# One pipeline over both attentions: twelve units in fourteen steps, and the output bias moved from TensorE to GpSimd

### What is the reference?

```python
x = x + tanh(g_xattn[0]) * scan_layer(ctx, layernorm(x))
x = x + tanh(g_ffn[0])   * experts(layernorm(x))
# attention 1: 32 heads of 8, keys and values from ctx
q = rope(layernorm(x) @ Wq);  k, v = split(ctx @ Wkv);  k = rope(k)
attn = softmax(q k^T / sqrt(8)) v
x = x + tanh(g_xattn[1]) * (attn @ Wout + bout)
# attention 2: 16 heads of 16, one chosen head's key and value per token, causal
h = layernorm(x)
best = argmax(h @ W_gate.T);  q, k, v = split(h @ W_qkv.T)
k_shared = k[best];  v_shared = v[best] * softmax(h @ W_gate.T)[best]
x = x + tanh(g_ffn[1]) * (softmax(causal(q k_shared^T / 4)) v_shared)
```

### What was edited?

Both attentions become one sequence of twelve units in steps 2 to 15, with one set of semaphores. `maxima_at` says in which slot each unit's maxima are made, `prob_of` which unit's exponentials a step holds, `turn_at` when a unit's maxima are turned. The maxima of unit 8 (batch 0 of attention 2) are made in step 9, beside the exponentials of unit 7. Step 10 has the maxima of unit 9 and no exponentials; steps 11 to 14 have the exponentials of units 8 to 11. The first half's projection goes from step 8 to step 7, through bank 7. The second half's layers stand in steps 11 and 12, beside exponentials of attention 2. Some PSUM copies go from VectorE to ScalarE. The bias `bout` is no longer added in PSUM by a matmul of one row: GpSimd scales it by the gate and adds it to the residual `x` beforehand.

```diff
+        maxima_at = {(v, i): range(16 * v + 2 * i, 16 * v + 2 * i + 2) for v in range(LAG, UNITS) for i in range(8)}
+        for v, s, i0, counts in ((8, 9, 4, (4,) * 4), (9, 10, 0, (2,) * 8), (10, 12, 3, (4,) * 4),
+                                 (11, 13, 0, (6, 4, 4, 2))):
+            for c in range(len(counts)):
+                n = 16 * v + sum(counts[:c])
+                maxima_at[s, i0 + c] = range(n, n + counts[c])
+        prob_of = {s: s - LAG for s in range(LAG, UNITS + LAG)}
+        prob_of.update({11: 8, 12: 9, 13: 10, 14: 11})
+        turn_at = {(v + 1, 1): v for v in range(1, UNITS)}
+        turn_at.update({(10, 4): 8, (11, 1): 9, (12, 7): 10, (13, 6): 11})
+        STEPS = range(LAG, 16)
...
+        def side_place(s, i):
+            return (0, 8 * (s - 8) + i - 1) if s < 11 else (1, 8 * (s - 11) + i)
...
-            store_q2(0)
-            for b in range(2):
-                sp.wait_ge(S("lt1"), 8 * (b + RING + 1))
-                load_q2(b)
-            load_m2(0)
-            store_q2(1)
-            for b in range(2, B):
-                sp.wait_ge(S("lt1"), 8 * (b + RING + 1))
-                load_q2(b)
-            for b in range(1, B):
-                load_m2(b)
+            for half in range(2):
+                store_q2(half)
+                for b in (2 * half, 2 * half + 1):
+                    sp.wait_ge(S("lt"), 8 * (b + RING + 1))
+                    load_q2(b)
+                for b in (2 * half, 2 * half + 1):
+                    load_m2(b)
...
                     for k in range(2):
-                        pe.matmul(dst, xnT[:, k, P * t:P * t + P], wout[:, k, :], start=(k == 0), stop=False)
-                    m = pe.matmul(dst, onesr[:, :], bout[:, :], start=False, stop=True)
+                        m = pe.matmul(dst, xnT[:, k, P * t:P * t + P], wout[:, k, :], start=(k == 0), stop=(k == 1))
...
+            for s in STEPS:
+                now = prob_of.get(s)
+                for i in range(8):
+                    turns = maxima_at.get((s, i), ())
+                    ahead = len(turns) if (s, i) == (13, 0) else (len(turns) + 1) // 2
+                    for n in turns[:ahead]:
+                        maxima(n)
+                    if (s, i) in turn_at:
+                        turn_maxima(s, turn_at[s, i])
+                    if now is not None:
+                        n = 8 * now + i
+                        if i == 0:
+                            pe.wait_ge(S(f"m_slot{now % RING}"), m_loaded(now))
+                        if n >= 2:
+                            pe.wait_ge(S("prob"), n - 1)
...
+                        m.then_inc(S("lt"), 1)
+                    for n in turns[ahead:]:
+                        maxima(n)
+                    if value_at(s, i) is not None:
+                        weighed_values(value_at(s, i))
+                    if i in (2, 4) and s - 1 in prob_of:
+                        turn_values(s, prob_of[s - 1], i // 2 - 1)
+                    side(s, i)
...
+            def add_bias(half):
+                pool.wait_ge(S("xn2"), 4 * half + 4)
+                for t in range(4 * half, 4 * half + 4):
+                    m = pool.tensor_tensor(x[:, t, :], x[:, t, :], bout[:, :], ALU.add)
+                m.then_inc(S("bias_added"), 1)
+
+            pool.wait_ge(S("ld_bout"), 16)
+            link(pool.tensor_scalar(bout[:, :], bout[:, :], tg[:, 1:2], 0.0, ALU.mult, ALU.add))
+            add_bias(0)
             rotate(pool, link, 0, 1)
```

The order of the side work in the new `side` of TensorE, cut to its places:

```diff
+                if (s, i) in ((6, 6), (10, 5)):
+                    pe.wait_ge(S("o_norm"), 8 * (half_at(s) + 1))
+                    turn_half(half_at(s), 0, 7, None, "a_turned")
...
+                if (s, i) == (7, 6):
+                    project(0, 0, 7)
+                if (s, i) == (7, 7):
+                    project(0, 1, 7)
+                if (s, i) == (10, 7):
+                    for c in range(2):
+                        project(1, c, c)
+                if p == 2:
...
+                    for k in range(2):
+                        turn_half(half, k, k, "xn3", "n3_turned")
+                if p == 3:
+                    pe.wait_ge(S(f"n3_out{half}"), 2)
+                    gate_logits(half, 1)
+                    q2_half(half, 0, 0)
+                if p == 4:
+                    pe.wait_ge(S("gl_read"), half + 1)
+                    q2_half(half, 1, 1)
+                if p == 5:
+                    for n in range(2):
+                        pe.wait_ge(S("q2_read"), 2 * half + n + 1)
+                        keys_values(4 * half + n, n)
+                if p == 6:
+                    for n in range(2):
+                        pe.wait_ge(S("kv_read"), 4 * half + n + 1)
+                        keys_values(4 * half + n + 2, n)
+                if p == 9:
+                    pe.wait_ge(S("kv_read"), 4 * half + 4)
+                    turn_keys(half, 0)
```

More of the change, by code:

```diff
@@ L239, in half_of, with m_loaded, value_at, half_at @@
             return u // 2 % 2
-        def m_loaded(tag, u):
-            return 48 * (u // RING + 1 if tag == "1" else UNITS // RING + 1)
+        def m_loaded(u):
+            return 48 * (u // RING + 1)
         ctx_jobs_of = {2: (0,), 3: (1,), 4: (2, 3), 5: (4, 5), 6: (6, 7), 7: (8, 9)}
         unit_after = {1: 2, 2: 3, 4: 4, 5: 5, 7: 6, 8: 7}
+        maxima_at = {(v, i): range(16 * v + 2 * i, 16 * v + 2 * i + 2) for v in range(LAG, UNITS) for i in range(8)}
[9 more added lines that the diff above has]
+        STEPS = range(LAG, 16)
+        def value_at(s, i):
+            if i == 0:
+                return 4 * prob_of[s - 1] + 3 if s - 1 in prob_of else None
+            return 4 * prob_of[s] + i // 2 - 1 if i % 2 == 0 and s in prob_of else None
+        def half_at(s):
+            return 0 if s < 8 else 1
+        def side_place(s, i):
+            return (0, 8 * (s - 8) + i - 1) if s < 11 else (1, 8 * (s - 11) + i)
         def y_bank(q):
@@ L648, in down, with maxima @@
                     m.then_inc(S("down"), 1)
-            def some_maxima(tag, maxima, s, i, jj, at=0):
-                n = 16 * s + 2 * i + jj
+            def maxima(n):
+                u, i, jj = n // 16, n % 16 // 2, n % 2
+                if n % 16 == 0:
+                    (ready1(u) if u < UNITS else ready2(u - UNITS))
                 if n >= 2:
-                    pe.wait_ge(S("max" + tag), n - 1)
-                maxima(s, i, jj, at).then_inc(S("logit" + tag), 1)
+                    pe.wait_ge(S("max"), n - 1)
+                (maxima1(u, i, jj) if u < UNITS else maxima2(u - UNITS, i, jj)).then_inc(S("logit"), 1)
             def ready1(u):
@@ L737, in _ @@
             pe.wait_ge(S("ld_heads"), 32)
[L739 to L795, removed]
@@ new lines, in weighed_values @@
+            def weighed_values(G):
+                u = G // 4
+                pe.wait_ge(S("prob"), 2 * G + 2)
+                if G:
+                    pe.wait_ge(S("o_copied"), G)
+                for kt in range(2):
+                    q0 = P * kt if u >= UNITS else 0
+                    for j in range(4):
+                        v = values1(G, kt, j) if u < UNITS else va2[:, 2 * (u - UNITS) + kt, :]
+                        m = pe.matmul(psum[32 * j:32 * j + 32, 6, q0:256], v,
+                                      Pb[2 * (G % 2) + kt][:, (256 - q0) * j:(256 - q0) * (j + 1)],
+                                      start=(kt == 0), stop=(kt == 1), skip_group_check=True,
+                                      tile_position=(0, 32 * j))
+                m.then_inc(S("o_sum"), 1)
@@ new lines, in turn_values @@
+            def turn_values(s, u, qt):
+                pe.wait_ge(S("o_copied"), 4 * u + 4)
+                pe.wait_ge(S("m_copied"), {9: 8, 10: 8 + qt, 12: 10, 13: 11, 14: 12, 15: 12}.get(s, s))
+                if u or qt:
+                    pe.wait_ge(S("o_norm"), 2 * u + qt)
+                for g in range(4):
+                    m = pe.transpose(psum[:, 7, P * g:P * g + P], osb[:, u % 2, 256 * g + P * qt:256 * g + P * qt + P],
+                                     ident[:, :])
+                m.then_inc(S("o_turned"), 1)
@@ new lines, in turn_maxima @@
+            def turn_maxima(s, u):
+                if s == LAG:
+                    pe.wait_ge(S("x2"), 4)
+                elif s == LAG + 1:
+                    pe.wait_ge(S("q_out"), 8)
+                else:
+                    pe.wait_ge(S("o_norm"), {10: 15, 11: 16, 12: 18, 13: 20}.get(s, 2 * (s - LAG - 1)))
+                if s == 7:
+                    pe.wait_ge(S("a_out0"), 2)
+                if s == 8:
+                    pe.wait_ge(S("x3"), 2)
+                if s == 11:
+                    pe.wait_ge(S("a_out1"), 2)
+                turn_m(u, 7)
@@ L832, in turn_keys, with side @@
                 m.then_inc(S("ks_turned"), 1)
[L834 to L845, removed]
-                    pe.wait_ge(S("a_out0"), 2)
+            def side(s, i):
+                half, p = side_place(s, i)
```

(220 more changed lines are left out.)

167 lines of the change are left out of this document (28 added, 139 removed).

### What does the profiler show before the change?

The page is one execution under the profiler, slowest core; times in us unless marked ns, Lnnn a source line. Parts: engine busy times, 40 slices in busy tenths (PEclk is TensorE's granted clock), DMA queues, the critical chain, the costliest instruction groups (busy, mean ns, idle before and its releaser), DMA issues. The chain is left out here.

```text
span 540.1 us, 7899 instructions
## 1 busy us (share of the span) xinstructions
PE 478.4 (89%) x2816; PEld 287.8 (53%) x2824; DVE 370.1 (69%) x667; ACT 270.8 (50%) x517; POOL 195.4 (36%) x224
## 2 busy tenths in 40 slices
PE   4369999899999999999999899989897796899995
PEld 1023367468667766867654555555544363445432
DVE  3797768996999898647877778773455579355212
ACT  3978966465555562422075666754444020344442
POOL 3345917999589547054335311101020030110100
PEclk9659979999999999999999999999899898699998
DMA  9818521554262157866761554300058007600001
GB/s 249 226 56 285 158 79 39 148 157 130 66 211 91 59 145 251 223 128 150 167 82 47 136 100 81 58 4 2 1 116 120 0 4 152 82 1 3 23 21 39
DMA packets 63570, 55.23 MB, mean 102 GB/s; under 512 B 6318, under 2 KB 52128, under 8 KB 63392
## 3 DMA queue, kind: packets, MB, share of 16 engines
q1 hardware_dynamic: 62668, 54.71, 40.9%
q10 hardware_dynamic: 864, 0.03, 0.1%
HBM read 45.35 MB, written 9.08 MB: 101 GB/s over the span
## 5 line engine op out<-in xcount | busy, mean ns | idle before, releaser
L1679 DVE TENSOR_REDUCE mx<-psum 128x2 f32<-128x512 f32 (+1 forms) x192 | 117.3, 643 | 56.0 <-PE psum L951 33.2
L1314 ACT ACTIVATE area<-psum 128x1024 f32<-128x1024 f32 x96 | 90.4, 952 | 73.0 <-PE psum L965 39.2
L1427 POOL TENSOR_TENSOR area<-area 128x1024 f32<-128x1024 f32 x31 | 74.0, 2391 | 45.8 <-DVE psum L1596 25.6
L626 PE MATMUL psum<-xnT,area 128*128 128x256 f32 x352 | 81.8, 380 | 1.1 <-DVE area L1729 1.1
L626 PEld LDWEIGHTS psum<-xnT,area 128*128 128x128 f32 x352 | 65.5, 190 | 17.1 <-issue 7.7
L1596 DVE TENSOR_TENSOR_SCAN psum<-psum,area 128x1024 f32<-128x1024 f32 x32 | 73.3, 2290 | 1.6 <-POOL area L1427 0.9
L536 PE MATMUL psum<-heads_w,ident 128*128 128x512 f32 x128 | 63.4, 618 | 6.1 <-DVE heads_w L1601 6.1
L1495 POOL TENSOR_SCALAR mr<-mx 128x32 f32<-128x32 f32 x12 | 2.9, 242 | 170.9 <-issue 102.7
L664 PE MATMUL psum<-area 72*128 72x256 bf16 x256 | 47.0, 273 | 6.7 <-issue 2.3
L1126 ACT ACTIVATE psum<-area,negA 128x255 f32<-128x255 f32 x128 | 52.9, 460 | 0.0
L644 PE MATMUL psum<-area 128*128 128x256 f32 x176 | 42.4, 380 | 0.5 <-DVE area L1731 0.5
(11 more groups left out here) (235 smaller groups left out, 720.0 us busy)
## 6 DMA issues: line engine op xcount, KB each, us to landing
area<-bcd SPq DMA_DIRECT2D x64, 256.0 KB, 3.5
kd<-parts SPq DMA_DIRECT2D x18, 256.0 KB, 3.9
area<-kd SPq DMA_DIRECT2D x8, 576.0 KB
area<-qd SPq DMA_DIRECT2D x24, 192.0 KB
area<-q2d SPq DMA_DIRECT2D x8, 384.0 KB
area<-twd SPq DMA_DIRECT2D x14, 128.0 KB, 3.4
qd<-parts SPq DMA_DIRECT2D x12, 128.0 KB, 4.3
q2d<-parts SPq DMA_DIRECT2D x12, 128.0 KB
```

Of the source, the lines that this page charges most:

```text
L626: m = pe.matmul(psum[:, 6 + g % 2, L * n:L * n + L], gate_up_w[:, 4 * f + 2 * n + k, :], xnT[:, k, L * q:L * q + L], start=(k == 0), stop= ...
L1314: act.activation(Pb[2 * (g % 2) + kt][:, 0:2 * w2n].rearrange("p (a b) -> p a b", a=2), psum[:, 2 + 2 * kt:4 + 2 * kt, 0:w2n], ACT.Exp, sc ...
L1427: pool.tensor_tensor(dBu[i % 2], w[i // PAIRS].unsqueeze(1).to_broadcast([P, 2, 2, L]), Bs[i % BCR].unsqueeze(2).to_broadcast([P, 2, 2, L] ...
L1679: v.tensor_reduce(mx[:, s % 2, qt, h:h + 2], psum[:, at + jj, 0:2 * n].rearrange("p (j k) -> p j k", j=2), AX.X, ALU.max).then_inc(S("max" ...
```

### How fast was the old version?

| | |
|---|---|
| median of the runs | 545.04 us |
| the profiled execution's own time | 541.91 us |
| its span in the profile | 540.1 us |
| PE busy | 478.4 us (89%) |
| DVE, ACT, POOL busy | 370.1, 270.8, 195.4 us |
| mean granted TensorE clock | 0.946 |

### Faster or slower?

New time over old: 0.9673, so faster.

| | before | after |
|---|---|---|
| median of the runs beside each other | 545.65 us (4 runs) | 527.3 us (525.37 to 531.93, 4 runs) |
| ratio to before, 95% interval | | 0.9673 (0.960 to 0.9746) |
| the profiled execution's own time | 541.91 us | 528.99 us |
| its span | 540.1 us | 527.2 us |
| PE busy | 478.4 us | 470.8 us |

A second comparison of the same two kernels, for the experiments, gave 533.82 us (532.26 to 535.51) beside 544.54 us: ratio 0.9795 (0.9732 to 0.9859). The gain is 18 us (13.9 to 21.8) in the first and 11 us (7.7 to 14.6) in the second. A ratio counts only the executions that lie within 1.5% of the fastest one of their kernel. The two profiled executions are 12.9 us apart, so the profiles account for that much and not for the 18 us of the medians.

What follows compares the result with a forecast made beforehand. TensorE was taken to set the time where the change acts. A ceiling of about 23 us, less 5 to 6 us given back, made 17.5 us less: 527.5 us, range 518 to 537.

Steps and rivals of the forecast that it cites:

- the bias: Eight bias matmuls leave TensorE, 2.8 us busy; the adds that replace them on GpSimd should cost nothing.
- The ceiling: Most that the change could save: idle time and low clock between the attentions plus the bias matmuls, about 23 us.
- The idle time: TensorE's idle time between the attentions, from 400 to 470 us: 12.8 us.
- GpSimd's adds: Adds that replace the bias matmuls, on a GpSimd mostly idle there; they should cost nothing.
- The clock: Two stretches between the attentions at granted clock 0.66 cost about 7.4 us; most of the 20.2 us should go.
- The give-back: Waiting in step 10 and for the maxima of units 10 and 11: 5 to 6 us off the ceiling.
- step 10: No exponentials there; 16 reductions, 8.9 us of VectorE, beside less TensorE work: 2 to 3 us of waiting.
- The late maxima of the last two batches: Maxima of units 10 and 11, turned one and two slots before first use; their DMA costs 2 to 3 us.
- The trip of the queries: Second half's queries through DRAM, between slot 3 of step 11 and of step 12: about 20 us, just enough.
- The forecast's way to the other side: The trip doesn't fit, TensorE waits at half clock, layer work isn't hidden: about 548 us; slower by over 0.3%: 0.04.

### Why was the prediction right in its total and where it was off?

The change takes the exponentials of attention 2's first units, which before came behind the second half's layers and the trip of its queries through DRAM, and puts them over both; and it takes the output bias off TensorE. Forecast were 527.5 us; measured were 527.3 us in the first comparison (545.65 us before) and 533.8 us in the second (544.5 us before), both inside 518 to 537. That the first is met within 0.2 us is luck: the same kernel took 6.5 us more in the second, where the gain of 10.7 us (7.7 to 14.6) doesn't reach the 17.5 us forecast, and errors of the sum offset each other.

**The main cause.** Two terms show outside the spread. One is that TensorE's waits between the attentions are covered: from 400 to 470 us its idle time went from 12.8 to 5.0 us and its clock to full, where it had been 0.66 in two stretches. With the exponentials moved one step later, so that the second half's layers stood alone again, the changed kernel took 551.0 us instead of 533.8, and with TensorE made to wait for the queries as well 561.2 us. Both are slower than the kernel before, so they show that the new order needs the overlap, and not how much it brought; the size is read from the idle time, 7.7 us less from attention 1 on. The other term is the bias: alone, on the kernel before, its removal made the time 7.4 us less (4.7 to 10.1), of which the trace shows 5.0 us as instructions on the chain.

**The ceiling: 12.8 us of idle time, 7.4 us of clock and 2.8 us of bias, 23 us together.** The idle time was read rightly, and the bias was not. The bias cost 5.0 us, not 2.8. The count of eight came from rows that began at 380 us and so held one half of the projection, and its eight entries were four matmuls at two instructions each. The Trainium skill, in FP8 and Floating Point Precision, TensorE Precision Notes, says that a true fp32 matmul takes four passes through the array. An estimate by that page would be 4 x 256 columns at 2.4 GHz, 0.43 us; the trace has 0.53 us for each fp32 matmul of 256 columns (1.06 us for two), 0.10 us above the estimate, and no run shows what these are. It also shows that a matmul of a single row costs no less (0.62 us). GpSimd's adds cost nothing that can be seen, as forecast: the first half's four took 2.8 us in a stretch in which GpSimd had waited 19.6 us for ScalarE before and still waits 15.5 us after.

**The clock: most of 20.2 us, 7.4 of them clock, should go.** The 7.4 us went from their place and came back elsewhere. In the first profiles the clock cost 10.1 us from attention 1 on before and 10.8 us after, while idle time fell by 7.7 us and work by 4.4. That the low clock has a price of its own was right: with small useless matmuls put into the waits of the kernel before, its clock stayed at 1.00 between the attentions and it took 5.8 us less (2.9 to 8.7), with nothing overlapped. The Trainium skill, in TensorE: Matmul & The Clock Gate, HAM oscillation, tells of a kernel whose waits for DMA bring the clock down again and again; the traces here agree that it falls behind waits, at 0.50 behind waits of 3.0 and 2.0 us for VectorE before and of 2.0 us for GpSimd after.

**The give-back: 2 to 3 us of waiting in step 10, and 2 to 3 us for the late maxima of units 10 and 11.** This is the step that failed, together with the count of the bias and with the clock that came back. Step 10, which has maxima and no exponentials, cost 4.0 us of idle time (410 to 425 us): 1.6 us are waits for VectorE's reductions, as the forecast had it, and 1.8 us are waits for VectorE's normalizing of attention 1's last unit. The late maxima of the last two batches were named as the way through a DMA; it was GpSimd's split of unit 10's maxima that TensorE waited for, 1.97 us, and 0.3 us for unit 11's DMA. What the forecast missed is that this wait carried the clock's price too: some 10 us at half clock. With this wait taken away (and one batch computed from other maxima) the last part of the kernel took 5.6 us less and its clock stayed full there. So the give-back was about 4 us in step 10 and 6 us at unit 10, 10 us and not the 5 to 6 forecast. The bias gave 2.2 us more than forecast, which offsets a part of it. The stretch ahead of attention 1, which the forecast didn't touch, was 1.5 us shorter in the profile after: its clock cost 3.4 us less and its idle time was 2.6 us more, by chance as far as is known.

**The trip of the queries: about 20 us, just covered.** It was covered. TensorE started unit 10's maxima at 461.3 us, 22.6 us after ScalarE began to read the queries at 438.6 us, and didn't wait for them, while the second batch's queries were still landing (DMA share 1.08 from 462.5 to 465 us). The forecast's way to the other side, a trip that doesn't fit and about 548 us, did not come about.

**What stays open.** The gain was 18 us in one comparison and 11 us in the other; between the two profiled executions of the changed kernel 6.2 of 6.5 us are clock, 5.1 of them in attention 1. Why the same wait is followed by a low clock in one execution and not in another was not settled: ahead of attention 1, TensorE waited about 1.5 us and then 0.3 to 0.6 us in both kernels, and the clock fell behind it after the change (0.66 from 269.9 to 285 us) and not before (1.00). How much of the gain is the overlap's by itself isn't sharp either: the second comparison's 11 us less the bias' 7.4 leave 3, the first one's 18 leave 11, and the balance of idle time says 7.7. The bias and the filled waits were not tried together, and what the earlier first half, the new order of the transfers and the PSUM copies moved to ScalarE bring was not measured apart.

### What carries over to other kernels?

A wait of TensorE that one removes can be worth more than its length, where a slow stretch follows it. So look at the granted clock just behind each wait, and price a wait that a new order creates in the same way: here 2 us of waiting cost 6. The price isn't fixed: one wait of 1.5 us had no slow stretch behind it before the change and, after it, one of some 10 us. When a term is counted from rows, take the instruction's whole line and see how many instructions one matmul became, before multiplying. When chance in the clock is as large as the effect, compare idle time, clock and work part by part, beside a fresh run of the same kernel.

### What did the runs show of the hardware?

- The low clock can last far longer than the wait ahead of it. With TensorE made to wait 16.6 us, it then ran at 0.50 for 35 us, from 460 to 495 us, with 35.00 us of busy time in them; in the kernel before, a wait of 3.0 us was followed by some 7 us of it, and with attention 2's exponentials one step later a wait of 2.2 us by 30 us of it (455 to 485 us, TensorE busy throughout).
- Work of no use can pay: 67 matmuls of 256 columns (about 0.11 us each) in the waits of TensorE before made the kernel 5.8 us faster (2.9 to 8.7).
- An fp32 matmul of 256 columns is two instructions in the trace. With a contraction of one row it took 0.62 us, with one of 128 rows 0.53 us; the rows that it saves save no time.
